# Implied semaphore waits taken out of the third layer of a four-layer graph network

**Profiler page.** The page is one execution under the profiler, slowest core; times in us unless marked ns, Lnnn a source line. Parts: engine busy times, 40 slices in busy tenths (PEclk is TensorE's granted clock), DMA queues, the critical chain, the costliest instruction groups (busy, mean ns, idle before and its releaser), DMA issues.

```text
span 4772.2 us, 29140 instructions
## 1 busy us (share of the span) xinstructions
PE 1461.7 (31%) x6129; PEld 728.3 (15%) x6129; DVE 2759.4 (58%) x5205; ACT 1648.2 (35%) x3774; POOL 3434.8 (72%) x3538
## 2 busy tenths in 40 slices
PE   7721111000000000002678888888833020000003
PEld 3610000000000000001323333333332010000002
DVE  4584443115555555556278888888875454444444
ACT  2232222220111111112368887888843222111221
POOL 7777777776777777776577777777354777777776
PEclk9855555555555555556889999999956555555555
DMA  7121111113222222222245555555441222222222
GB/s 277 51 74 52 52 53 53 53 51 57 76 80 80 80 80 80 79 79 73 52 160 211 193 211 211 200 204 213 192 133 53 79 74 76 79 79 79 79 79 75
DMA packets 183560, 502.26 MB, mean 105 GB/s; under 512 B 91670, under 2 KB 94044, under 8 KB 167112
## 3 DMA queue, kind: packets, MB, share of 16 engines
q1 hardware_dynamic: 66584, 316.93, 17.4%
q0 software_dynamic: 114560, 181.19, 14.7%
q10 hardware_dynamic: 2224, 2.13, 0.2%
HBM read 185.63 MB, written 314.17 MB: 105 GB/s over the span
## 4 chain that ended last, share of the span: by engine, by line
POOL 23%; issue 11%; PE 6%; DVE 6%; ACT 5%; DMA 3%; DVEq 0%; ACTq 0%; POOLq 0%; SPq 0%
POOL AR L193 23%; PE ps L1373 3%; DMA AR<-xt,Si 3%; DVE AR L1522 2%; PE ps L1357 2%; ACT AR L1508 2%; ACT AR L1364 1%; DVE AR L1332 1%; ACT AR L1349 1%; PE ps L1227 0%; PE ps L1388 0%; ACT AR L1381 0%; ACT AR L1503 0%; ACT AR L1467 0%; DVE AR L1491 0%
## 5 line engine op out<-in xcount | busy, mean ns | idle before, releaser
L193 POOL DMA_INDIRECT AR<-xt,Si x2496 | 2410.3, 966 | 810.1 <-issue 706.4
L193 POOL DMA_INDIRECT AR<-y,R x752 | 721.0, 959 | 232.3 <-issue 227.6
L1357 PE MATMUL ps<-AR,WLR 128*128 128x512 f32 x1248 | 619.9, 620 | 124.1 <-ACT AR L1364 124.1
L1522 DVE SCALAR_TENSOR_TENSOR AR<-AR,gf 128x390 f32<-128x390 f32 x780 | 483.9, 620 | 73.9 <-ACT AR L1508 70.8
L1833 DVE TENSOR_TENSOR AR<-AR,ps 128x2048 f32<-128x2048 f32 (+1 forms) x53 | 186.7, 3523 | 561.7 <-DMA AR<-xt,Si 561.7
L1508 ACT ACTIVATE AR<-AR 128x64 f32<-128x64 f32 x1664 | 498.2, 349 | 0.0
L1792 ACT COPY AR<-AR 128x2048 f32<-128x2048 f32 (+1 forms) x53 | 189.0, 3565 | 753.2 <-DVE AR L1851 753.2
L1364 ACT ACTIVATE AR<-ps 128x512 f32<-128x512 f32 x624 | 370.1, 593 | 84.8 <-PE ps L1357 83.5
L885 DVE SCALAR_TENSOR_TENSOR AR<-ps,AR 128x1024 f32<-128x1024 f32 x52 | 102.6, 1973 | 426.5 <-DMA AR<-xt,Si 426.0
L1159 PE MATMUL ps<-AR,ones 128*128 128x384 f32 (+1 forms) x6 | 3.7, 759 | 1070.4 <-DVE AR L1110 1070.4
L949 ACT ACTIVATE ps<-AR 128x17 f32<-128x17 f32 (+1 forms) x52 | 9.8, 188 | 854.9 <-DVE AR L936 828.0
(11 more groups left out here) (345 smaller groups left out, 3534.6 us busy)
## 6 DMA issues: line engine op xcount, KB each, us to landing
s<-AR SPq DMA_DIRECT2D x51, 3168.0 KB
s<-AR SPq DMA_DIRECT2D x51, 1024.0 KB, 4.0
AR<-xt,Si POOLq DMA_INDIRECT x2496, 2.5
s<-AR SPq DMA_DIRECT2D x53, 512.0 KB, 2.7
s<-AR SPq DMA_DIRECT2D x51, 528.0 KB, 2.8
y<-AR SPq DMA_DIRECT2D x24, 1024.0 KB, 4.1
AR<-y,R POOLq DMA_INDIRECT x752, 2.4
xt<-X SPq DMA_DIRECT2D x21, 224.0 KB, 2.5
```

The source lines that it names most:

```text
L193: g.indirect_dma_start(out=o, out_offset=None, in_=table, in_offset=bass.IndirectOffsetOnAxis(ap=idx, axis=0)).then_inc(S[sem], 16)
L1357: t.matmul(PS[2 + k % 3][:], WLR[:, ch * P:(ch + 1) * P], XT2[:, u % 6, :], start=True, stop=True).then_inc(S["pm"], 1)
L1522: m = v.scalar_tensor_tensor(out=Sv[:, j, 0:HW], in0=Sv[:, j - 1, 0:HW], scalar=gf[:, c * CH + j:c * CH + j + 1], in1=Sv[:, j, 0:HW], op0= ...
```

**Old kernel.**

| | before |
|---|---|
| median of 3 runs (lowest to highest) | 4778.61 us (4776.01 to 4783.59) |
| profiled execution: its time, its span | 4774.58 us, 4772.2 us |
| TensorE busy, share of the span | 1461.7 us, 31% |
| VectorE (DVE) | 2759.4 us, 58% |
| ScalarE (ACT) | 1648.2 us, 35% |
| GpSimd (POOL) | 3434.8 us, 72% |

**Task.**

```python
gl = (x @ W_l).reshape(n, H, F_OUT)            # H = 6, F_OUT = 64
gr = (x @ W_r).reshape(n, H, F_OUT)
s = jax.nn.leaky_relu(gl[src] + gr[dst], NEG_SLOPE)
e = jnp.einsum('ehf,hf->eh', s, att)
m = jax.ops.segment_max(e, dst, num_segments=n)
p = jnp.exp(e - m[dst])
denom = jax.ops.segment_sum(p, dst, num_segments=n)
alpha = p / (denom[dst] + 1e-16)
msg = alpha[:, :, None] * gl[src]
out = jax.ops.segment_sum(msg, dst, num_segments=n)
out = out.mean(axis=1) + bias
...
x = _layernorm(x + _L2_gnn_ref(x, edge_index, ...), axis=-1)
```

**Modification.** Waits are taken out of the third layer's functions where another wait, and the order of an engine's own work, imply them. In four places a wait is put in place of others. GpSimd waited ahead of every second gather for a product of VectorE and one of ScalarE in the chunk that had the buffer before; it now waits for one step of VectorE in that chunk. Half of the fills wait for an earlier step instead of the fill before. `step2` waits at even columns for the step before and no longer for the product as well, and at odd columns only for ScalarE's product (in the last four chunks also for the step before). The others are waits dropped, or kept only for the first chunk. No arithmetic and no transfer changes.

```diff
--- before.py
+++ after.py
@@ -1308,8 +1308,7 @@
         def g2_chunk(e, c, general):
             for j in range(CH):
                 if c >= NX and j % 2 == 0:
-                    e.wait_ge(S["p2"], p2_end(c - NX) - 7 + j // 2)
-                    e.wait_ge(S["ap"], 33 * (c - NX) + 1 + 2 * (j + 2))
+                    e.wait_ge(S["t2"], 16 * (c - NX) + j + 1)
                 sem = f"g_{2 * (c % NX) + j // 8}"
                 gather(xsv(c)[:, j, :], xt2, Si[:, c * CH + j:c * CH + j + 1], "to" if general else sem)
             if general:
@@ -1328,7 +1327,12 @@
                 e.wait_ge(S["xdi"], 32)
                 v.tensor_copy(cur[:, 0, D:P], xi2[:, 0:D]).then_inc(S["f2"], 1)
                 return
-            e.wait_ge(S["f2"], 16 * c + j)
+            if c < 4:
+                e.wait_ge(S["f2"], 16 * c + j)
+            elif j % 2 and (c > 4 or j > 1):
+                e.wait_ge(S["t2"], 16 * (c - 4) + j - 1)
+            else:
+                e.wait_ge(S["f2"], 16 * c + j)
             v.copy_predicated(cur[:, j, D:P], bc(gi[:, c * CH + j:c * CH + j + 1], [P, D]),
                               cur[:, j - 1, D:P] if j else prv[:, CH - 1, D:P]).then_inc(S["f2"], 1)
 
@@ -1336,22 +1340,22 @@
             c, q = divmod(u, NGR)
             if q % 2 == 0:
                 e.wait_ge(S["f2"], 16 * c + 4 * q + 8)
-            if u >= 2:
-                e.wait_ge(S["at"], u - 1)
+            if u == 2:
+                e.wait_ge(S["at"], 1)
             for i in range(4):
                 m = t.transpose(PS[u % 2][:, i * P:(i + 1) * P], xsv(c)[:, 4 * q + i, :], ident[:])
             m.then_inc(S["pt"], 1)
 
         def pt_a(e, u):
             e.wait_ge(S["pt"], u + 1)
-            if u >= 6:
+            if u >= 6 and u % NGR == 2:
                 e.wait_ge(S["pe"], (u - 6) // NGR + 1)
             s.copy(XT2[:, u % 6, :], PS[u % 2][:]).then_inc(S["at"], 1)
 
         def pm_t(e, u, ch):
             k = 3 * u + ch
-            if ch == 0:
-                e.wait_ge(S["at"], u + 1)
+            if ch == 0 and u == 0:
+                e.wait_ge(S["at"], 1)
             if k >= 3:
                 e.wait_ge(S["ar"], k - 2)
             t.matmul(PS[2 + k % 3][:], WLR[:, ch * P:(ch + 1) * P], XT2[:, u % 6, :], start=True, stop=True).then_inc(S["pm"], 1)
@@ -1359,7 +1363,7 @@
         def pm_a(e, u, ch):
             k = 3 * u + ch
             e.wait_ge(S["pm"], k + 1)
-            if ch == 0 and u >= 5:
+            if ch == 0 and u >= 5 and u % NGR == 1:
                 e.wait_ge(S["pe"], (u - 5) // NGR + 1)
             s.activation(RL2[:, u % 5, ch * 512:(ch + 1) * 512], PS[2 + k % 3][:], ACT.Relu).then_inc(S["ar"], 1)
 
@@ -1368,7 +1372,8 @@
                 e.wait_ge(S["ae"], c)
             for q in range(NGR):
                 u = c * NGR + q
-                e.wait_ge(S["ar"], 3 * u + 3)
+                if ch == 0:
+                    e.wait_ge(S["ar"], 3 * u + 3)
                 w_, m_ = (A8[:, ch, :], RL2[:, u % 5, ch * 512:(ch + 1) * 512]) if ch < 3 else (Vm[:], XT2[:, u % 6, :])
                 m = t.matmul(PS[6][32 * q:32 * q + 32, :], w_, m_, start=(ch == 0), stop=(ch == 3))
             if ch == 3:
@@ -1376,8 +1381,6 @@
 
         def pe_a(e, c):
             e.wait_ge(S["pe"], c + 1)
-            if c:
-                e.wait_ge(S["pf"], c)
             s.copy(ETs, PS[6][:]).then_inc(S["ae"], 1)
 
         def pf_t(e, c):
@@ -1433,13 +1436,12 @@
             if c == 0 and i in (1, 5):
                 return
             n = q2_at(c) + (i - 1 if c == 0 and i else i)
-            if n:
+            if i > 1:
                 e.wait_ge(S["q2"], n)
             if i == 0:
                 e.wait_ge(S["ab"], c + 1)
-                e.wait_ge(S["init"], 17)
-                if c:
-                    e.wait_ge(S["am"], c)
+                if c == 0:
+                    e.wait_ge(S["init"], 17)
                 m = v.tensor_copy(Bf[:, :, 1:CH], bc(Bn[:, c * CH + 1:(c + 1) * CH].unsqueeze(1), [P, H, CH - 1]))
             elif i == 1:
                 m = v.scalar_tensor_tensor(out=eb[:, :, 0], in0=Sp[:, CH - 1, HW:], scalar=Bn[:, c * CH:c * CH + 1],
@@ -1461,14 +1463,10 @@
         def exp2_a(e, c):
             n_ = H * (CH + 1) if c else H * CH
             e.wait_ge(S["q2"], q2_at(c + 1))
-            if c:
-                e.wait_ge(S["p2"], p2_end(c - 1))
             s.activation(pw2[:, 0:n_], pf2[:, c % 2, 0:n_], ACT.Exp).then_inc(S["ax"], 1)
             s.activation(pf2[:, c % 2, 0:n_], pf2[:, c % 2, 0:n_], ACT.Exp).then_inc(S["ax"], 1)
             if c >= 2:
                 e.wait_ge(S[f"s_{c % 2}"], stored_before(2, c % 2) + 16 * (c // 2))
-            if c >= 2:
-                e.wait_ge(S["p2"], p2_end(c - 2) + 1)
             s.copy(s2v(c)[:, :, HW:].rearrange("p j h -> p h j"), mb2).then_inc(S["am"], 1)
 
         def carry2(e, c):
@@ -1485,7 +1483,8 @@
             cols = slice(2 * k, 2 * k + 2)
             pe_ = pw2[:, 0:H * CH].rearrange("p (h j) -> p j h", h=H)
             if k == 0:
-                e.wait_ge(S["ax"], 2 * c + 1)
+                if c == 0:
+                    e.wait_ge(S["ax"], 1)
                 if c >= 2:
                     e.wait_ge(S[f"s_{c % 2}"], stored_before(2, c % 2) + 16 * (c // 2))
             v.tensor_tensor(s2v(c)[:, cols, 0:n * 65].rearrange("p j (h d) -> p j h d", h=n)[:, :, :, 0:D],
@@ -1496,9 +1495,6 @@
 
             Sv, pe_ = s2v(c), p2v(c)
             if i == 0:
-                if c >= 2:
-                    e.wait_ge(S[f"s_{c % 2}"], stored_before(2, c % 2) + 16 * (c // 2))
-                    e.wait_ge(S["p2"], p2_end(c - 2) + 1)
                 e.wait_ge(S["ax"], 2 * c + 2)
                 s.copy(Sv[:, :, 0:HW].rearrange("p j (h d) -> p j h d", h=H)[:, :, :, D].rearrange("p j h -> p h j"),
                        pe_).then_inc(S["ap"], 1)
@@ -1511,11 +1507,11 @@
             if c == 0 and j == 0:
                 return
             Sv = s2v(c)
-            if j % 2 == 0 or (c == 0 and j == 1):
-                e.wait_ge(S["p2"], p2_end(c) - 7 + j // 2)
+            if j == 0 or (c == 0 and j == 1):
+                e.wait_ge(S["p2"], p2_end(c) - 7)
+            elif j % 2 == 0 or c + 4 >= NCH:
+                e.wait_ge(S["t2"], 16 * c + j - 1)
             e.wait_ge(S["ap"], 33 * c + 1 + 2 * (j + 1))
-            if c or j > 1:
-                e.wait_ge(S["t2"], 16 * c + j - 1)
             if j == 0:
                 m = v.tensor_tensor(Sv[:, 0, 0:HW], Sv[:, 0, 0:HW], tmp2.rearrange("p h d -> p (h d)"), ALU.add)
             else:
```

**Estimate beforehand.** The prediction took GpSimd's gathers, with no idle stretch, to bound the kernel where the change acts. It summed 0 in the stream and -2 us in the tail to 4776.5 us, range 4768 to 4785.

**After the run.** Run time stayed within half a per cent, up by 0.30%.

The changed kernel takes 4792.45 us (median of 12 runs, 4788.23 to 4798.29) against 4776.63 us for the kernel before, measured beside it (12 runs): ratio 1.0030, 95% interval 1.0021 to 1.0039, or 15.8 us more. The profile has 27423 instructions in place of 29140, so the waits did go.

A forecast was written before the change was run, and what follows sets the result against it.

The forecast's parts named there:

- GpSimd sets the pace and VectorE has slack: Third layer, 2540 to 3360 us: GpSimd's gathers and gaps make 817 of 820 us; VectorE waits 62.3 us in 700.
- the waits on GpSimd are free, and the new one does not bind: Ahead of every second gather: gaps are 0.30 us with or without waits; the wait for a later step should not block.
- Sum: 0 in the stream: Third layer's run of gathers: what VectorE, ScalarE and TensorE save becomes longer waits for gathers, so 0 us change.
- The strongest way to slower: GpSimd's gathers: denser VectorE disturbs them, 0.02 us more on each of 832, 4795 us; slower by over 0.2%: chance 0.05.
- The tail: After the last gather: VectorE works off about four chunks, 64 steps each shedding 0.03 us, -2 us.

**Why the prediction was wrong.**

**The main cause of the outcome.** The third layer runs at the pace of GpSimd's 832 gathers. A gather that begins while VectorE runs a step (`step2`, the addition along the edges, with both inputs in SBUF) can be held: it ends about 0.82 us after the end of the step, where an undisturbed one takes 0.94 us. With waits gone from the steps, the gathers' busy time rose by 16.1 us (832.5 to 848.6 us), and the kernel's time by 15.8 us (ratio 1.0030, interval 1.0021 to 1.0039). No more gathers begin under a step than before (302, and 328 before). But those that begin in its first 0.05 us were let through before (35, mean 0.944 us) and are held after (37, mean 1.343 us); that is 14.8 of the 16.1 us. With one input of the steps read from PSUM, the kernel before and the changed one took 4738.38 and 4737.25 us: without that collision the change makes no difference that can be measured.

**That GpSimd sets the pace and VectorE has slack: right.** Gathers and gaps fill 632 + 617 x 0.305 = 820 of 820 us after, too, and VectorE's waits for gathered rows grew from 62.3 to 75.9 us.

**That the waits on GpSimd are free, and the new one does not bind: right.** The idle time ahead of the 832 gathers was 253.6 us before and after. With GpSimd's part of the change alone the kernel took 4779.15 us, ratio 1.0003 (0.9993 to 1.0013).

**"Sum: 0 in the stream": this step failed.** It took the length of a gather as given and asked only about the gaps. What VectorE saved was said to turn into longer waits for gathers and nothing else; but with fewer waits ahead of them the steps also hold gathers that they let through before. The term was 832 x 0.019 = 16 us. VectorE's part alone brought it (4793.54 us, ratio 1.0029, interval 1.0018 to 1.0039), and the changed kernel with only the steps' waits put back lost it (4776.81 us, ratio 1.0007, interval 0.9997 to 1.0016).

**The strongest way to slower was named, with its size, and given 1 chance in 20.** It said 0.02 us on each of 832 gathers and 4795 us, for a denser VectorE that disturbs the gathers; 0.019 us and 4792.45 us came. That the size fits so well is luck, as no row gave the 0.02. It was left outside the range, though the trace held more: gathers of 0.94 and of 1.42 us side by side, and VectorE's instructions under each. A look at the two timelines would have shown that the collisions cost 832.5 - 832 x 0.943 = 48 us, so a change to VectorE's steps could move the time either way, and the range had to be wider both ways.

**The tail: not confirmed, and small.** Two us less were forecast, from 0.03 us for each of 64 steps, an estimate that no row gave and no run shows for the tail. From the last gather to GpSimd's next instruction it took 93.08 us before and 92.15 us after, 0.9 us less. But with the steps' waits put back it took 91.01 us, so 0.9 us cannot be put down to them. Where nothing holds VectorE up, two steps together gave 0.09 us (a round of 1.94 us in place of 2.03).

**What stays open.** Why a gather that begins 0.02 to 0.05 us after a step is let through in one kernel and held in the other. The traces tie it to the waits of the steps at even columns: with three (GpSimd's part alone, or the steps' waits put back) the mean was 0.957 and 0.943 us, with two (VectorE's part alone, or waits added at odd columns only) 1.356 and 1.294 us. VectorE's round of two columns went with it, 2.03 and 1.94 us, and no kernel had the one without the other. Nor is it settled whether the third wait matters or that the wait for the step before comes last. ScalarE's and TensorE's part was not run alone; the other runs leave it no room beyond their intervals.

**What to carry to other kernels.**

Where gathers issued by GpSimd set the pace, look at their length, not only at the gaps: if lengths vary, lay the other engines' timelines beside them. A change that only speeds up an engine with slack can still slow the kernel, when that engine's instructions hold up the one that has none. Counting collisions is not enough, either: here they became fewer and cost more. A gain lies in the collision itself: here one input in PSUM in place of SBUF took 39 us (0.8%) off the kernel. That is the most to be had, since the edit left out real work on the sums.

**What the runs showed of the hardware.**

- Of the gathers that began under a step and took over 1.00 us, 164 of 181 before and 205 of 258 after ended 0.80 to 0.83 us after the end of the step; the others ended later, up to 1.03 us after it. The longest took 1.50 us, against 0.94 us undisturbed. Under a product of 512 elements with one input in PSUM gathers kept their 0.94 us. The Trainium skill, page "SBUF — State Buffer", section "SBUF: two separate sides", has this rule: VectorE holds the shared ports for operations with two SBUF inputs, and a GpSimd operation that reads SBUF waits if it comes second. The runs agree for most gathers: with one input in PSUM their mean went from 1001 to 948 ns.
- Gathers that began in the first 0.05 us of a step were not held in the kernel before (35, mean 0.944 us) and mostly were after (32 of 37 took over 1.00 us).
- The same section says that whichever of the two starts first has the ports for its whole instruction. The steps do not show that: of those that began inside a gather (472 before and 492 after, from 2540 to 3360 us) none took more than 0.63 us, where the median of all steps is 0.62. Here most gathers wait for steps, and steps not for gathers.
- Waits whose condition has long been met cost no time between VectorE's instructions (three at odd columns: 0.13 us from fill to step, as with one), nor between gathers (0.30 us with and without).
